# Third and fourth pass of a graph network: one of the two last edge groups gets its rows from TensorE instead of a gather

## The edit

In both passes group 200 becomes a picked group, and only group 201 is gathered. GpSimd leaves out group 200's four gathers in each pass. The key one-hots, the pick, the mask and the relations of group 200 are made in the last turns, where nothing of that kind was made before. After the last whole turn VectorE selects group 200's relation, scales group 201, and then splits and stacks both. Four small copies more prepare the source keys in pass 2, and SyncE loads one more line of keys in each pass.

```diff
@@ -37,11 +37,12 @@
 TURNS3 = (GROUPS - 2) // TURN3
+PICKED3 = TURNS3 + 1
 SPAN, PICKS = 10, (0, 3, 7)
 PAIRS = (GROUPS - 2) // (2 * SPAN)
-N_PICKED = 2 * PAIRS * len(PICKS)
+N_PICKED = 2 * PAIRS * len(PICKS) + 1
 SLOTS = [m for m in range(SPAN) if m not in PICKS]
-COLS4, COLS3 = N_PICKED * TILE_G // 2, TURNS3 * TILE_G
+COLS4, COLS3 = N_PICKED * TILE_G // 2, PICKED3 * TILE_G
 BLOCKS, BLOCKS3, TAIL = LO4 // P + 1, LO8 // P + 1, 32
@@ -376,11 +377,11 @@
                               .rearrange("p (h r) -> p h r", h=8)).then_inc(s_tab, 16)
-            with eng.Fori(1, TURNS3) as i:
+            with eng.Fori(1, PICKED3) as i:
                 load_keys(0, i)
                 load_blocks(0, i)
-            eng.wait_ge(s_oh[0], TURNS3)
-            eng.wait_ge(s_mask_e[0], TURNS3)
+            eng.wait_ge(s_oh[0], PICKED3)
+            eng.wait_ge(s_mask_e[0], PICKED3)
             load_keys(1, 0)
@@ -440,7 +441,7 @@
             for g in range(GROUPS):
-                slot = g % TURN3 - 1 if g < GROUPS - 2 else g - (GROUPS - 2)
+                slot = g % TURN3 - 1
                 if slot < 0:
@@ -452,7 +453,7 @@
             for g in range(GROUPS):
-                m = g % SPAN if g < GROUPS - 2 else SLOTS[g - (GROUPS - 2)]
+                m = g % SPAN
                 if m in PICKS:
@@ -565,7 +566,7 @@
             def turn_sources():
-                eng.wait_ge(s_srow, 2 * len(PICKS) + 2)
+                eng.wait_ge(s_srow, 2 * len(PICKS) + 6)
                 eng.wait_ge(s_recd, 1)
@@ -668,10 +669,9 @@
             turn3(0, 2)
-            with eng.Fori(1, TURNS3 - 2) as i:
+            with eng.Fori(1, TURNS3 - 1) as i:
                 turn3(i, 2)
-            turn3(TURNS3 - 2, 1)
-            turn3(TURNS3 - 1, 0)
+            turn3(TURNS3 - 1, 1)
             for g in (GROUPS - 2, GROUPS - 1):
@@ -735,11 +735,11 @@
                         relate4(n + 2, b)
-                    if ahead and place == 4:
+                    if place == 4:
                         relate4(n + 3, 1 - b)
                         relate4(n + 4, b)
-                    if ahead and place in PICKS:
+                    if place in PICKS and (ahead or place == PICKS[0]):
                         c = PICKS.index(place)
@@ -1111,14 +1111,17 @@
                     for q, place in enumerate(PICKS):
-                        to = bit[:, 2 * a * COLS4:2 * (a + 1) * COLS4].rearrange("p (t q u) -> p t q u", q=len(PICKS), u=TILE_G)
+                        to = bit[:, 2 * a * COLS4:2 * (a + 1) * COLS4 - TILE_G].rearrange("p (t q u) -> p t q u", q=len(PICKS), u=TILE_G)
                         of = s[:, 0:2 * PAIRS * SPAN * TILE_G].rearrange("p (t k) -> p t k", k=SPAN * TILE_G)
                     at = 4 * COLS4 + a * COLS3
-                    v.tensor_copy(bit[:, at:at + COLS3].rearrange("p (t u) -> p t u", u=TILE_G),
+                    v.tensor_copy(bit[:, at:at + TURNS3 * TILE_G].rearrange("p (t u) -> p t u", u=TILE_G),
                                   s[:, 0:TURNS3 * TURN3 * TILE_G].rearrange("p (t k) -> p t k", k=TURN3 * TILE_G)[:, :, 0:TILE_G])\
                      .then_inc(s_srow, 1)
+                last_picked = slice((GROUPS - 2) * TILE_G, (GROUPS - 1) * TILE_G)
+                for s, end in ((s_lo4, 2 * COLS4), (s_hi4, 4 * COLS4), (s_lo8, 4 * COLS4 + COLS3), (s_hi8, 4 * COLS4 + 2 * COLS3)):
+                    v.tensor_copy(bit[:, end - TILE_G:end], s[:, last_picked]).then_inc(s_srow, 1)
                 eng.wait_ge(s_rest, 1)
@@ -1508,17 +1511,17 @@
             turn3(0, 2)
-            with eng.Fori(1, TURNS3 - 2) as i:
+            with eng.Fori(1, TURNS3 - 1) as i:
                 turn3(i, 2)
-            turn3(TURNS3 - 2, 1)
-            turn3(TURNS3 - 1, 0)
+            turn3(TURNS3 - 1, 1)
             rests3(GROUPS - 3, 1, (GROUPS - 3) % 4)
             stack3(GROUPS - 3, 1, (GROUPS - 3) % 4)
+            g = GROUPS - 2
+            select_relation(2, g, TURNS3, 0, 4)
+            scale_rows(2, g + 1, 1, 0, 2 * TURNS3 + 1)
             for r in range(2):
-                g = TURN3 * TURNS3 + r
-                scale_rows(2, g, r, r, 2 * TURNS3 + 1)
-                rests3(g, r, g % 4)
-                stack3(g, r, g % 4)
+                rests3(g + r, r, (g + r) % 4)
+                stack3(g + r, r, (g + r) % 4)
             eng.wait_ge(s_late, 80)
@@ -1572,11 +1575,11 @@
                             mask_picked4(n + 2, b)
-                        if ahead and place == 5:
+                        if place == 5:
                             mask_picked4(n + 3, 1 - b)
                             mask_picked4(n + 4, b)
-                        if ahead and place in (1, 4, 8):
+                        if place == 1 or ahead and place in (4, 8):
                             c = (1, 4, 8).index(place)
@@ -1594,11 +1597,12 @@
             stack4(GROUPS - 3, TURN - 1)
+            g = GROUPS - 2
+            select_relation(3, g, N_PICKED - 1, 0, 4 + (N_PICKED - 1) % 2)
+            scale_rows(3, g + 1, 1, 0, 2 * PAIRS + 1)
             for r in range(2):
-                g = TURN * TURNS + r
-                scale_rows(3, g, r, r, 2 * PAIRS + 1)
-                rests4(g, r)
-                stack4(g, r)
+                rests4(g + r, r)
+                stack4(g + r, r)
             eng.wait_ge(s_scat[3], 1 + GROUPS)
```

## The program it belongs to

```python
def _rgcn_layer(x, src, dst, edge_type, W, root, bias):      # W: 8 relations
    out = x @ root + bias
    x_src = x[src]
    for r in range(W.shape[0]):
        mask = (edge_type == r).astype(x.dtype)
        s = segment_sum(x_src * mask[:, None], dst, num_segments=x.shape[0])
        cnt = segment_sum(mask, dst, num_segments=x.shape[0])
        out = out + (s / clip(cnt, 1.0)[:, None]) @ W[r]
    return out
h = relu(_rgcn_layer(x, src, dst, edge_type, W1, root1, b1))   # 16 -> 32, pass 3
h = _rgcn_layer(h, src, dst, edge_type, W2, root2, b2)         # 32 -> 16, pass 4
```

## The kernel as it stood

| what | value |
|---|---|
| time, median of 3 | 4108.84 us (4105.62 to 4109.83) |
| profiled execution | 4096.99 us, span 4094.9 us |
| PE busy | 3671.8 us (90%) |
| VectorE (DVE) busy | 3692.1 us (90%) |
| ScalarE (ACT) busy | 3152.4 us (77%) |
| GpSimd (POOL) busy | 2911.6 us (71%) |
| chain that ended last | POOL 43%, PE 32%, issue 15%, DVE 7%, DMA 2% |
| 3400 to 3500 us (pass 4), busy | PE 96.66, DVE 89.99, ACT 75.08, POOL 76.15 us of 100 |
| 2980 to 3000 us (pass 3), busy | PE 19.68, DVE 19.61, ACT 11.66, POOL 15.43 us of 20 |

### One profiled run, no edit

The page is one execution under the profiler, slowest core; times in us unless marked ns, Lnnn a source line. Parts: engine busy times, 40 slices in busy tenths (PEclk is TensorE's granted clock), DMA queues, the critical chain, the costliest instruction groups (busy, mean ns, idle before and its releaser), DMA issues.

```text
span 4094.9 us, 87412 instructions
## 1 busy us (share of the span) xinstructions
PE 3671.8 (90%) x22345; PEld 2253.2 (55%) x22428; DVE 3692.1 (90%) x10417; ACT 3152.4 (77%) x7710; POOL 2911.6 (71%) x2900
## 2 busy tenths in 40 slices
PE   7999999999997777677677779999999989999997
PEld 5777777777775333333333335555555545555554
DVE  9999999999998999999999978778887779999997
ACT  7999999999996798888888835455554547777776
POOL 7666666666663777777777747777777757777776
PEclk9999999999998899999988989999999999999999
DMA  3222222222221122121121221111111121212121
GB/s 70 46 44 45 45 45 45 45 45 45 45 45 38 36 41 40 40 42 39 41 40 40 41 49 19 19 20 20 20 19 19 19 36 29 29 27 30 27 29 17
DMA packets 221490, 146.71 MB, mean 36 GB/s; under 512 B 71098, under 2 KB 220686, under 8 KB 221296
## 3 DMA queue, kind: packets, MB, share of 16 engines
q0 software_dynamic: 92544, 37.95, 10.5%
q1 hardware_dynamic: 96448, 81.09, 7.7%
q10 hardware_dynamic: 32432, 26.95, 2.2%
HBM read 113.63 MB, written 32.12 MB: 36 GB/s over the span
## 4 chain that ended last, share of the span: by engine, by line
POOL 43%; PE 32%; issue 15%; DVE 7%; DMA 2%; DVEq 0%; ACT 0%; SPq 0%; POOLq 0%; ACTq 0%
POOL rows L421 30%; PE PS L479 20%; POOL rows L463 14%; PE PS L506 6%; PE PS L495 2%; PE PS L484 2%; PE PS L650 1%; DMA rows<-y_d,cidx_i 1%; DVE prod L1192 1%; DVE ysb L1468 1%; DVE stk L1176 1%; DVE msg L1334 1%; DVE ysb L1478 0%; DVE prod L1417 0%; DMA y_d<-ysb 0%
## 5 line engine op out<-in xcount | busy, mean ns | idle before, releaser
L479 PE MATMUL PS<-low,stk 128*116 128x392 bf16 (+1 forms) x7272 | 1409.6, 343 | 276.5 <-DVE stk L1176 276.3
L479 PEld LDWEIGHTS PS<-low,stk 128*116 128x116 bf16 (+1 forms) x7272 | 817.0, 123 | 729.4 <-DVE stk L1176 379.0
L421 POOL DMA_INDIRECT rows<-in_x,ysb x808 | 847.7, 1049 | 406.0 <-DVE prod L1192 217.7
L421 POOL DMA_INDIRECT rows<-row_d,ysb x808 | 790.2, 978 | 299.5 <-issue 244.7
L421 POOL DMA_INDIRECT rows<-y_d,cidx_i x708 | 712.0, 1006 | 261.3 <-issue 211.8
L463 POOL DMA_INDIRECT rows<-y_d,cidx_i x568 | 558.7, 984 | 197.0 <-issue 173.0
L1192 DVE TENSOR_TENSOR prod<-PS,rows 128x640 f32<-128x640 f32 x808 | 626.7, 817 | 23.2 <-PE PS L506 3.6
L1176 DVE TENSOR_TENSOR stk<-high,part 128x464 bf16<-128x464 bf16 (+1 forms) x1212 | 461.7, 408 | 0.2
L798 ACT ACTIVATE ldist<-k,s_lo 128x392 bf16<-128x392 f16 x808 | 436.0, 610 | 9.8 <-DVE ysb L1105 1.3
L650 PE MATMUL PS<-low,stk 128*128 128x392 bf16 x2448 | 420.7, 330 | 22.4 <-DVE stk L1478 22.2
L650 PE MATMUL PS<-ysb 128*128 128x392 bf16 x2400 | 410.5, 329 | 6.0 <-DVE ysb L1478 5.7
(11 more groups left out here) (250 smaller groups left out, 6614.0 us busy)
## 6 DMA issues: line engine op xcount, KB each, us to landing
hid_d<-hids ACTq DMA_DIRECT2D x404, 64.0 KB
hids<-hid_d SPq DMA_DIRECT2D x202, 128.0 KB
attr<-in_attr SPq DMA_DIRECT2D x202, 112.0 KB
rows<-y_d,cidx_i POOLq DMA_INDIRECT x1276, 2.4
rows<-in_x,ysb POOLq DMA_INDIRECT x808
rows<-row_d,ysb POOLq DMA_INDIRECT x808
key_r<-srow_d SPq DMA_DIRECT2D x85, 128.0 KB, 3.2
hi_r<-srow_d SPq DMA_DIRECT2D x85, 128.0 KB, 3.2
```

Of the source, the lines that this page charges most:

```text
L421: eng.indirect_dma_start(rows[r][:, u * (width + room) + room:(u + 1) * (width + room)], None, table, bass.IndirectOffsetOnAxis(idx[:, g * ...
L479: last = mm(PS[0:cols, ACC + half, 0:LO8], stk[b][:, part_, u * cols:(u + 1) * cols], low[b][:, u, half * LO8:(half + 1) * LO8], start=Fal ...
```

## On the chip

The kernel needs nearly the same time, 0.23% more.

The changed kernel took 4117.64 us (median of 12 runs, 4109.79 to 4123.69) against 4108.47 us (12 runs, 4105.07 to 4110.60) of the kernel before: ratio 1.0023, 95% interval 1.0015 to 1.0031, or 9.2 us slower. The forecast was 4111 us, 4105 to 4117.

A forecast was written before the change was run, and what follows sets the result against it. Gathers were taken to set the pace in pass 3, PE (97% busy) and VectorE (90%) in pass 4. Pass 3 +0.5 us, pass 4 +2 us, copies under 1 us: +2.5 us, 4111 us, range 4105 to 4117.

The forecast's parts named there:

- list of terms: Ends of passes 3 and 4: +0.5 us and +2 us; pass 2's copies under 1 us together; sum +2.5 us.
- Little of the gathers' saving can be used: End of pass 3: group 201's rows land 5.2 us earlier, only 1.85 us wait saved, selection about 2.3 us more; +0.5 us.
- Pass 4 costs 2 us of its own: End of pass 4: longer selection, one-hots, masking and pick outweigh 0.94 us wait saved; +2 us, between 0 and +4.
- The extra pick in pass 3 is absorbed: Pass 3: the pick and its one-hots lie where VectorE waits for gathers, so they add nothing.
- GpSimd hands on the whole saving: Passes 3 and 4: eight gathers of 1.3 us saved in full, about 4098 us; faster by over 0.2% given 0.05.

## Looking back

### Why the prediction was wrong

The measured time lies 0.6 us above the range, and the kernel is slower by 0.2%, which was given 7 in 100. What the forecast added up was nearly right; what it left out was worth 8.7 us.

- **The main cause.** VectorE's instructions for pass 4's loop are loaded anew in every turn, and VectorE stands still 1.9 to 2.1 us at each of the seven jumps back to the loop's start. Before, it waited some 0.9 us for ScalarE at that place. The way across the jump, from one relation selection to the next, became 1.24 us longer, 8.7 us in all seven by the trace, where the medians differ by 9.2 us (6 to 13 us by the interval). The loop itself is unchanged, 338 instructions. It only begins 84 instructions earlier, because one turn of pass 3 that was written out ahead of it is now in pass 3's own loop. With 84 idle instructions put ahead of pass 4's loop the changed kernel took 4110.2 us against 4111.2 us for the old one beside it (ratio 1.0000, 0.9991 to 1.0009); with 44 put ahead of it the old kernel took 4117.0 us (1.0016, 1.0007 to 1.0025). Between 3500 and 4000 us the queue by which instructions are loaded carried 36 to 38 packets in all five kernels whose traces have the stall (the changed kernel, the old one moved by 30, 40 and 44 instructions, and pass 3's change alone), and 3 in the three that don't (the old kernel, the changed one moved back, and pass 4's change alone).
- **The step of the forecast that failed** is its list of terms. It counted operations at the ends of the passes and put every turn between them at nothing, without a reason beyond this, that its operations are the same. The change of pass 3's loop bounds in the diff got no price. The range, 6 us to either side, held only errors of the terms that were counted. In place of the nothing the runs showed 8.7 us in pass 4's turns.
- **Little of the gathers' saving can be used: right.** The rows of group 201 no longer hold VectorE, and the forecast said that the selection of 2.3 us more eats the 1.85 us of wait. In pass 3, from the moment VectorE takes group 200 to PE's last matmul, it was 13.1 us, and is 14.0 us: +0.9 us where +0.5 was forecast.
- **Pass 4 costs 2 us of its own: right.** With the loop at its old place pass 4 took 725.8 us, and 725.5 us with pass 4's part alone, against 724.0 us: +1.5 to +1.8 us. Some 1 us of it is in the last half pair, from the added one-hots, mask and pick; the tail from group 200 on grew from 8.3 to 8.8 us.
- **The extra pick in pass 3 is absorbed: right, to some tenths of a us.** Whole passes can't show it: pass 3 took 930.0 to 936.6 us in the three kernels that have the change there, and 927.8 to 936.0 us in the five that don't. VectorE's last turn can: from its selection for group 192 to its taking of group 200 it was 37.1 us in those five, and 37.3 to 37.6 us in the three. The waits for gathers that the forecast leans on are there: 104 of them for 177 gathered groups in pass 3 of the old kernel, of 1.65 us on average where it says about 2.
- **GpSimd hands on the whole saving (4098 us), the strongest way to the other side: wrong.** The last gather of pass 4 was issued 2.8 us earlier than before, and the end came 12.8 us later in that execution. That GpSimd's gathers head the chain of waits told only that they were never idle, not that they held VectorE: in 3400 to 4000 us VectorE never waited for a gather.

How the placement works is in part still open. The packets are of 8 KB, and there are some five for each turn of the loop (33 more in 500 us, at 73.7 us a turn), though at 128 instructions a packet the loop fills only 2.6 of them. That is what one would see if it spans four, one more is loaded past its end, and the engine holds four, but this is argued and not shown. Against its place in the old kernel the loop could lie 2 instructions later for free, but not 30, 40 or 44 later, nor 84 or 86 earlier. By the built program's own count, 30 later was expected to be free: the loop then ends 5 instructions short of a multiple of 128. As an estimate from these seven placements, blocks of 128 fit them all if the loaded program has some 6 to 33 instructions more ahead of the loop than the built one's count. No run tests that. Blocks of 256 would not fit with any offset: a loop that two such blocks still hold when it lies 2 instructions later, and no longer when it lies 30 later, would be held 84 earlier too.

The Trainium skill, "Runtime: NRT & Kernel Launch", section "Instruction fetch mechanics", says that most engines have an instruction memory of 32 KiB (512 instructions) filled in order, and that a taken branch whose target isn't in the loaded window waits for a fetch. The traces agree on the stall at the branch, 1.89 us and more, and a loop of 338 instructions, which is less than those 512, did stay loaded in three kernels. They don't agree on the 16 KiB blocks that the section names: the packets of this queue are of 8 KB.

The times bear out the sign of the loss better than its size. The old kernel with the loop moved by 44 instructions lost 5.8 us (3 to 10 us), where its turns in the trace grew by 10.4 us. With the change in pass 3 alone the kernel took 4114.9 us, 1.0010 (1.0001 to 1.0019) of the time before, where its seven steps give 1.0021. This isn't explained; the traces of both have the steps, and the second interval nearly reaches that value.

### What to carry to other kernels

Where a change adds or takes instructions ahead of a long hardware loop, compare the loop's turns as well, even if not one of its operations changed. Here one wait put down to "issue" at the first operation of each turn, with more packets in the instruction queue (36 in 500 us, and 3 before), was the sign that the loop no longer stayed loaded. Then move the loop by idle instructions ahead of it before judging the change: this one of 338 instructions was pushed over by 30, and in the changed kernel 84 put it right. In a forecast, a change of what is written out and what is looped deserves a rival of its own, priced by the number of turns times what one stall adds. In this kernel a turn became 1.3 to 2.0 us longer on average, depending on the place.

### What the runs showed of the hardware that was not expected

- The same VectorE loop of 338 instructions ran with 3 packets in the instruction queue in 500 us at some places in the program, and with some five 8 KB packets more for each turn at others, with 1.9 to 2.3 us of standstill at the jump back. A move by 2 instructions did nothing, one by 30 was enough.
- Of such a standstill of 1.89 us only 1.03 us was new, because VectorE waited 0.86 us for ScalarE there anyway; at the first jump another 0.21 us came in the two comparisons behind it.
- GpSimd's gathers took 0.94 to 1.4 us each, but for a few (the longest 2.02 us), with 0.30 us between them, almost without a pause, in passes 3 and 4. Between 3400 and 4000 us, in pass 4, VectorE still waited for none of them.
